# Graph attention and routed experts: the sloped sum of scores goes through PSUM, statistics stand between the leaky steps

## The chip, the cores and the metric

The kernel runs on one core of a Trainium2 chip. The metric is the time of one execution on the device in microseconds (us); lower is better. Engines: PE (TensorE), DVE (VectorE), ACT (ScalarE), POOL (GpSimd) and SP (SyncE, which only issues DMAs here).

## The reference, cut to what matters

`x` is 32 graphs of 256 nodes with 128 features, `adj` a sparse 0/1 matrix per graph. First comes graph attention with a residual, then a top-2 mixture of eight experts with a residual.

```python
h = einsum('bnd,od->bno', layernorm(x), W)
e = (h @ a_left)[:, :, None] + (h @ a_right)[:, None, :]
e = where(e > 0, e, 0.2 * e)              # the leaky step
e = where(adj == 0, -1e9, e)
x = x + einsum('bij,bjd->bid', softmax(e, -1), h)
xf = layernorm(x)
top_w, top_i = top_k(xf @ Wg + bg, 2)     # softmax of top_w gives the weights
x = x + sum over e of w_e * (gelu(xf @ W1[e] + b1[e]) @ W2[e] + b2[e])
```

## The kernel before

**Batches.** The attention stage takes the 32 graphs in NB = 8 batches of G = 4 graphs. A graph has GT = 2 row tiles of 128 rows, so a batch has BT = 8 tiles, and the scores of a batch lie in the SBUF tile `S`, [128, 8, 256] in float32. The engines run side by side, each through a queue of its own in program order, with semaphores between them. Their function `batch(i, j, l, more)` interleaves three batches: the scores of batch i, the residual and second layer norm of batch j = i - 1, and the routing of batch l = i - 2.

**Scores.** For batch i, DVE writes the mask into `S` (`mask`, L825: -1e30 where `adj` is 0). `right_scores` (L833) adds the right scores, which PE left in PSUM (`AR`), and takes the row maxima. `row_maxima` (L842, L843) makes `negm`, the negative of the leaky maximum. ACT's `add_left` (L434) adds the left score of each row to `S` in place, one ACTIVATE per tile, and signals `s_sum` for each graph g. DVE's `leaky(i, g)` (L849) then computes max(0.2 * S, S) for both tiles of a graph in one instruction and signals `s_leaky`. ACT's `probs` (L441) takes the exponential, PE's `turn_probs` (L619) transposes it into one of the two PSUM banks `PT`, ACT's `turned_probs` (L423) copies it out, PE's `attend` (L628) multiplies it with `h`, and DVE's `residual` (L855) adds the result to `X`.

**The order on DVE in one batch.** The residual of two graphs of j; masks 0 and 1; `right_scores` 0 and 1; masks 2 and 3; the choice of experts for l; the other residuals; `right_scores` 2 and 3; `destinations(l)`; `row_maxima(i)`; `rows(l)` (L918 to L920, which completes the rows that POOL scatters and signals `s_pack`); `statistics(1, j)` (eight BN_STATS, L791); the four leaky steps; `factors` (the variance and a chain of Newton steps for 1/sqrt, L800 to L814); `second_norm` (L862). In batch 0 and batch 1 DVE also runs `statistics(0, i + 2)` behind `row_maxima`, and there is no `rows`.

**The order on ACT around the change.** `scaled_weights` (L484); `add_left(i)`, all eight tiles; `second_pack(l)` (L462); then `probs` of the four graphs with `turned_probs` between them.

**POOL.** For each batch of rows: eight scatters by indirect DMA (L369) of the first choices, once `s_pack` is there; `low_weights` (L378), two subtractions over [128, 512] that split the weights of one expert; eight more scatters for the second choices. `low_weights(0)` runs ahead of all of them, once ACT's `scaled_weights(0)` is done. When every scatter has landed, the expert stage begins: SP loads sorted rows, PE, ACT and DVE run 71 tiles of experts, POOL scatters their outputs. Last, the outputs are gathered and added to `X`.

**PSUM.** The two banks `PT` hold the transposed probabilities and, in `turn_second`, the transposes of the second norm.

Of the kernel before, what the change touches and what calls it, by code (L numbers as in the profile page):

```python
# [21 lines left out]
ALU = mybir.AluOpType  # L22
ACT = mybir.ActivationFunctionType
# [3 lines left out]
P = 128  # L27
EPS = 1e-5
SLOPE = 0.2
# [6 lines left out]
def graph_moe(nc, x, adj, W, a, Wg, bg, W1, b1, W2, b2, out):  # L36
    B, N, D = x.shape
# [3 lines left out]
    GT = N // P  # L41
    G = 4
    BT = G * GT
# [28 lines left out]
    with ExitStack() as ctx:  # L72
        def sb(name, shape, dt=F32):
            return ctx.enter_context(nc.sbuf_tensor(name, shape, dt))

        def sem(name):
            return ctx.enter_context(nc.semaphore(name))
# [34 lines left out]
        scale = sb("scale", [P, 4])  # L112
# [4 lines left out]
        S = sb("S", [P, BT, N])  # L117
# [9 lines left out]
        h_sb = sb("h_sb", [P, G, GT, D + 1])  # L127
        pT = sb("pT", [P, G, 2 * N])
        rmax = sb("rmax", [P, BT])
        nsum = sb("nsum", [P, BT])  # L130
        negm = sb("negm", [P, BT])
        psum_p = sb("psum_p", [P, BT])
        rsum = sb("rsum", [P, BT])

# [67 lines left out]
        s_leaky = sem("s_leaky")  # L202
# [47 lines left out]
        PT = [bank[3], bank[4]]  # L250
# [151 lines left out]
        def _(act):  # L402
# [27 lines left out]
            def add_left(i):  # L430
                act.wait_ge(s_negm, i + 1)
                for g in range(G):
                    for t in range(g * GT, (g + 1) * GT):
                        last = act.activation(S[:, t, :], S[:, t, :], ACT.Identity,  # L434
                                              bias=h_sb[:, g, t % GT, D:])
                    last.then_inc(s_sum, 1)

            def probs(i, g):
# [140 lines left out]
        def _(pe):  # L579
# [33 lines left out]
            def turn_probs(j, g):  # L613
                pe.wait_ge(s_p, j * G + (g + 1))
                if g >= 2:
                    pe.wait_ge(s_pts, j * G + (g - 1))
                for n in range(GT):
                    for t in range(GT):
                        last = pe.transpose(PT[g % 2][:, n * N + t * P:n * N + (t + 1) * P],  # L619
                                            S[:, g * GT + t, n * P:(n + 1) * P], ident[:, :])  # L620
                last.then_inc(s_pt, 1)
# [131 lines left out]
        def _(dve):  # L753
# [83 lines left out]
            def row_maxima(i):  # L837

                left = h_sb[:, :, :, D].rearrange("p g t -> p (g t)")
                dve.wait_ge(s_s, i * G + G)  # L840
                dve.wait_ge(s_h, i * G + G)
                att(dve.scalar_tensor_tensor(nsum[:, :], rmax[:, :], -1.0, left, ALU.mult, ALU.subtract))  # L842
                dve.scalar_tensor_tensor(negm[:, :], nsum[:, :], SLOPE, nsum[:, :], ALU.mult, ALU.min  # L843
                                         ).then_inc(s_negm, 1)

            def leaky(i, g):
                dve.wait_ge(s_sum, i * G + (g + 1))
                both = S[:, g * GT:(g + 1) * GT, :]
                dve.scalar_tensor_tensor(both, both, SLOPE, both, ALU.mult, ALU.max).then_inc(s_leaky, 1)  # L849

            def residual(j, g):
                dve.wait_ge(s_av, j * G + (g + 1))
# [59 lines left out]
            def rows(l):  # L912
                pack, target = packs[l % 2], targets[l % 2]

                hi = pack[:, 0, :, 0:D // 2].bitcast(F16)
                lo = pack[:, 0, :, D // 2:D].bitcast(F16)
                dve.wait_ge(s_phi, l + 1)
                dve.scalar_tensor_tensor(lo, xn2[:, :, :], X_SCALE, hi, ALU.mult, ALU.subtract)  # L918
                dve.tensor_copy(pack[:, :, :, D].bitcast(U32), y_row[:, :, bass.ds(l * BT, BT)])
                dve.tensor_copy(target[:, :, :], target_f[:, :, :]).then_inc(s_pack, 1)  # L920
# [22 lines left out]
            def batch(i, j, l, more, weights=False, shared=True):  # L943


                if l is not None:
                    rout.begin(l * ROUT)
                if j is not None:
                    dve.wait_ge(s_p, j * G + G)
                    att(dve.reciprocal(rsum[:, :], psum_p[:, :]))  # L950
                    residual(j, 0)
                    residual(j, 1)
                if i is not None:
                    for g in range(G if l is None else 2):
                        mask(i, j, g)
                    if weights:
                        dve.wait_ge(s_x, 32)
                        last = statistics(0, 1)
                        dve.wait_ge(s_xn, Q)
                        factors([0], last)  # L960
                        norm.begin(2 * NORM)
                        link(dve.tensor_reduce(wmax[:, 2:3], b1T[:, 0:E * C], AX, ALU.max,
                                               apply_absolute_value=True), s_v)
                        dve.tensor_copy(wmax[:, 3:4], wmax[:, 2:3])
                        maximum(0, w1f, s_w1)
                    right_scores(i, 0)
                    right_scores(i, 1)
                    if l is not None:
                        mask(i, j, 2)
                        mask(i, j, 3)  # L970
                    if weights:
                        maximum(1, w2f, s_w2).then_inc(s_amax, 1)
                if l is not None:
                    first_choice(l, i + 2 if more else None)
                    second_choice(l)
                if j is not None:
                    residual(j, 2)
                    residual(j, 3)
                if l is not None:
                    picks_total(l)  # L980
                if i is not None:
                    right_scores(i, 2)
                    right_scores(i, 3)
                if l is not None:
                    destinations(l)
                if i is not None:
                    row_maxima(i)
                if more and l is None:
                    dve.wait_ge(s_x, i * 16 + 48)
                    dve.sem_inc(s_vturn, 1)  # L990
                    last = statistics(0, i + 2)
                if l is not None:
                    rows(l)
                if j is not None:
                    dve.wait_ge(s_x1, j * G + G)
                    dve.sem_inc(s_vturn, 1)
                    last = statistics(1, j)
                if i is not None:
                    for g in range(G):
                        leaky(i, g)  # L1000
                if weights:
                    scales()
                if more:
                    dve.wait_ge(s_xn, i * Q + 2 * Q)
                if more or j is not None:
                    factors(([0] if more else []) + ([1] if j is not None else []), last)
                if j is not None:
                    second_norm(j, shared)
# [138 lines left out]
```

## Time and profile before

| what | us |
|---|---|
| median of 3 runs | 540.3 |
| lowest and highest run | 539.95 and 541.15 |
| the profiled execution's own time | 540.64 |
| its span | 538.9 |
| busy in the span: DVE | 436.1 |
| busy in the span: PE | 334.7 |
| busy in the span: POOL | 317.3 |
| busy in the span: ACT | 312.4 |

A trace row is an instruction or a group of them: when it starts, how long it takes, the engine, the line of the kernel, what it writes and reads, and in brackets how long the engine stood idle before it and what released it. The attention stage runs from the start to about 270 us, the experts from there to about 500 us, and the rest adds the outputs. Neighbouring instructions on DVE and ACT overlap by their first and last parts, so what an instruction costs its engine is the distance to the next start, not its duration.

### The profile page before, as it was taken

The page shows a single profiled execution, that of the slowest core. Times are in us where ns is not written, and L with a number is a line of the kernel's source. Part 1 is how long each engine was busy: PE and PEld are TensorE (multiplying, and loading weights), DVE is VectorE, ACT ScalarE, POOL GpSimd, SP SyncE. Part 2 cuts the span into 40 slices and gives each one's busy share as a digit, 9 for nine tenths or more (in the row PEclk, how much of TensorE's full clock was granted, in tenths as well). Part 3 has the DMA queues.
Part 4 walks back from the last instruction along what each step waited for, and adds up shares of the span by engine and source line. Part 5 has one row for each costly group of instructions (what it writes and reads, how often), then busy time and mean ns, then how long its engine had stood idle before and what let it go on. Part 6 is the DMA issues. An engine that isn't in the chain of part 4 may idle for free.

```text
span 538.9 us, 12316 instructions
## 1 busy us (share of the span) xinstructions
PE 334.7 (62%) x3465; PEld 306.5 (57%) x3465; DVE 436.1 (81%) x1304; ACT 312.4 (58%) x713; POOL 317.3 (59%) x302
## 2 busy tenths in 40 slices
PE   1646839393939485230029999999999999910000
PEld 1535739392938474230018999999999999910000
DVE  5988999989998889868009999998999999910897
ACT  3478888788888958311017767776776777600000
POOL 2000128787878788886723777777777777774000
PEclk9768797788879787755559999999999999975555
DMA  8963041424223111111425655554454443112996
GB/s 264 320 154 119 0 123 42 157 58 143 89 75 114 50 44 47 44 44 49 127 50 72 109 100 106 109 105 98 94 92 96 95 84 75 51 42 78 334 345 181
DMA packets 115313, 58.98 MB, mean 109 GB/s; under 512 B 63995, under 2 KB 108960, under 8 KB 115252
## 3 DMA queue, kind: packets, MB, share of 16 engines
q1 hardware_dynamic: 97872, 36.63, 28.8%
q0 software_dynamic: 8640, 16.87, 10.5%
q10 hardware_dynamic: 8740, 4.72, 2.9%
q8 instruction: 32, 0.52, 0.4%
q14 instruction: 29, 0.24, 0.2%
HBM read 25.85 MB, written 23.94 MB: 92 GB/s over the span
## 4 chain that ended last, share of the span: by engine, by line
POOL 51%; issue 29%; DVE 5%; DMA 5%; SPq 3%; PE 2%; ACT 2%; DVEq 1%; POOLq 1%; ACTq 0%
POOL expert_rows L369 25%; POOL expert_out L392 22%; DVE X L1116 4%; DMA X<-in_x_dram 3%; SPq L290 2%; POOL w1l L378 2%; POOL w2l L378 2%; DMA wf<-expert_out 1%; DVEq L1116 1%; POOLq L392 1%; PE bank L619 1%; ACT xn L412 1%; PE bank L628 1%; SPq L286 1%; SPq L284 1%
## 5 line engine op out<-in xcount | busy, mean ns | idle before, releaser
L392 POOL DMA_INDIRECT expert_out<-y_sb,tag x142 | 158.0, 1113 | 60.9 <-issue 42.7
L562 ACT ACTIVATE S<-bank,b1T,inv 128x256 f32<-128x256 f32 x284 | 137.4, 564 | 82.4 <-PE bank L723 82.2
L737 PE MATMUL bank<-w2h,adj_sb 128*128 x568 | 100.2, 219 | 1.3 <-DVE hl L1087 1.2
L738 PE MATMUL bank<-w2l,adj_sb 128*128 x568 | 99.8, 219 | 0.0
L739 PE MATMUL bank<-w2h,hl 128*128 x568 | 99.8, 219 | 0.0
L721 PE MATMUL bank<-xT,w1h 128*128 128x256 f16 x284 | 78.4, 276 | 31.9 <-DMA xT<-expert_rows 31.9
L1087 DVE SCALAR_TENSOR_TENSOR hl<-S,scale,adj_sb 128x1024 f16<-128x1024 f32 x71 | 91.2, 1284 | 2.5
L1085 DVE TENSOR_SCALAR adj_sb<-S,scale 128x1024 f16<-128x1024 f32 x71 | 61.9, 872 | 35.2 <-ACT S L562 32.5
L369 POOL DMA_INDIRECT expert_rows<-pack_even,target_even x64 | 68.7, 1074 | 36.3 <-issue 18.3
L369 POOL DMA_INDIRECT expert_rows<-pack_odd,target_odd x64 | 68.4, 1069 | 23.0 <-issue 20.0
L723 PE MATMUL bank<-xT,w1l 128*128 128x256 f16 x284 | 78.3, 276 | 0.0
L722 PE MATMUL bank<-xT,w1h 128*128 128x256 f16 x284 | 78.3, 276 | 0.0
L619 PE MATMUL bank<-ident,S 128*128 128x128 f32 x128 | 28.8, 378 | 58.2 <-ACT S L441 58.2
L737 PEld LDWEIGHTS bank<-w2h,adj_sb 128*128 128x128 f16 x568 | 55.5, 98 | 3.6 <-issue 2.6
L619 PEld LDWEIGHTS bank<-ident,S 128*128 128x128 f32 x128 | 21.4, 196 | 62.5 <-ACT S L441 62.5
L1116 DVE SCALAR_TENSOR_TENSOR X<-wf,wts,X 128x128 f32 x128 | 35.3, 347 | 26.1 <-DMA wf<-expert_out 23.1
L738 PEld LDWEIGHTS bank<-w2l,adj_sb 128*128 128x128 f16 x568 | 55.5, 98 | 1.5 <-issue 0.2
L739 PEld LDWEIGHTS bank<-w2h,hl 128*128 128x128 f16 x568 | 55.5, 98 | 0.0
L721 PEld LDWEIGHTS bank<-xT,w1h 128*128 x284 | 28.1, 99 | 34.7 <-issue 32.0
L628 PE MATMUL bank<-h_sb,pT 128*128 128x128 f32 x256 | 46.1, 347 | 0.6 <-DVE rmax L833 0.6
L628 PEld LDWEIGHTS bank<-h_sb,pT 128*128 128x128 f32 x256 | 42.8, 257 | 1.8 <-issue 1.0
L1096 DVE SCALAR_TENSOR_TENSOR y_sb<-bank,inv,b_rep 128x256 f32<-128x256 f32 x71 | 33.9, 478 | 1.8 <-PE bank L739 1.2
(147 smaller groups left out, 678.0 us busy)
## 6 DMA issues: line engine op xcount, KB each, us to landing
adj_sb<-in_adj_dram SPq DMA_DIRECT2D x8, 1024.0 KB
wf<-expert_out SPq DMA_DIRECT2D x32, 256.0 KB, 5.8
X<-in_x_dram SPq DMA_DIRECT2D x8, 512.0 KB, 7.8
out_dram<-X ACTq DMA_DIRECT2D x16, 256.0 KB, 5.8
expert_out<-y_sb,tag POOLq DMA_INDIRECT x142
wf<-in_L_ffn_W_dram SPq DMA_DIRECT2D x1, 2048.0 KB, 12.8
xT<-expert_rows SPq DMA_TRANSPOSE x71
tag<-expert_rows SPq DMA_DIRECT2D x71, 1.0 KB
```

The lines of the kernel that those rows point to most:

```text
L369: pool.indirect_dma_start(rows_d[:, :], bass.IndirectOffsetOnAxis(ap=targets[b % 2][:, c, t:t + 1], axis=0), packs[b % 2][:, c, t, :], Non ...
L392: pool.indirect_dma_start(y_d[:, :], bass.IndirectOffsetOnAxis(ap=tag[:, s % TS, half, :].bitcast(U32), axis=0), y_sb[:, s % YR, half * P: ...
L562: ins = act.activation(hid[:, k, c * T:(c + 1) * T], Z[k][c // 2][:, (c % 2) * T:(c % 2 + 1) * T], ACT.Gelu, bias=b1T[:, bass.ds(e * C + c ...
L628: last = pe.matmul(AR[g % 2][:, t * P:(t + 1) * P], pT[:, g, n * N + t * P:n * N + (t + 1) * P], h_sb[:, g, n, 0:D], start=(n == 0), stop= ...
L721: pe.matmul(z, hi, xT[:, s % XS, 0:T], start=True, stop=False)
L722: pe.matmul(z, hi, xT[:, s % XS, T:2 * T], start=False, stop=False)
L723: last = pe.matmul(z, lo, xT[:, s % XS, 0:T], start=False, stop=True)
L737: pe.matmul(y, hh[:, u % 4, at], hi, start=(c == 0), stop=False)
L738: pe.matmul(y, hh[:, u % 4, at], lo, start=False, stop=False)
L739: last = pe.matmul(y, hl[:, u % 4, at], hi, start=False, stop=(c == C - 1))
L1087: dve.scalar_tensor_tensor(hl[:, k, :], hid[:, s % 2, :], scale[:, 2:3], hh[:, k, :], ALU.mult, ALU.subtract).then_inc(s_split, 1)
L1116: last = dve.scalar_tensor_tensor(xt, yf[:, k, c, t, :], wts[:, c, bass.ds(q * FT + t, 1)], xt, ALU.mult, ALU.add)
```

## The change

`add_left` no longer writes back to `S`. It computes 0.2 * S + 0.2 * left and writes it to the PSUM bank `PT[g % 2]`; `S` keeps the sum without the left score. The new tile `left_low` holds 0.2 * left and is made by one small DVE instruction in `row_maxima`. The leaky step is one instruction per tile of 256 columns instead of one per graph of 512: (S + left) max PT. Since there are two banks, ACT waits before graphs 2 and 3 for leaky steps 0 and 1, and PE's transposes of graphs 0 and 1 wait for leaky steps 2 and 3, which read the same banks. In DVE's order, leaky steps 0 and 1 now stand ahead of `statistics(1, j)`, and 2 and 3 behind it.

```diff
--- before.py
+++ after.py
@@ -129,6 +129,7 @@
         rmax = sb("rmax", [P, BT])
         nsum = sb("nsum", [P, BT])
         negm = sb("negm", [P, BT])
+        left_low = sb("left_low", [P, BT])
         psum_p = sb("psum_p", [P, BT])
         rsum = sb("rsum", [P, BT])
 
@@ -430,9 +431,11 @@
             def add_left(i):
                 act.wait_ge(s_negm, i + 1)
                 for g in range(G):
-                    for t in range(g * GT, (g + 1) * GT):
-                        last = act.activation(S[:, t, :], S[:, t, :], ACT.Identity,
-                                              bias=h_sb[:, g, t % GT, D:])
+                    if g >= 2:
+                        act.wait_ge(s_leaky, i * G + (g - 1))
+                    for t in range(GT):
+                        last = act.activation(PT[g % 2][:, t * N:(t + 1) * N], S[:, g * GT + t, :], ACT.Identity,
+                                              bias=left_low[:, g * GT + t:g * GT + t + 1], scale=SLOPE)
                     last.then_inc(s_sum, 1)
 
             def probs(i, g):
@@ -614,6 +617,8 @@
                 pe.wait_ge(s_p, j * G + (g + 1))
                 if g >= 2:
                     pe.wait_ge(s_pts, j * G + (g - 1))
+                else:
+                    pe.wait_ge(s_leaky, j * G + (g + 3))
                 for n in range(GT):
                     for t in range(GT):
                         last = pe.transpose(PT[g % 2][:, n * N + t * P:n * N + (t + 1) * P],
@@ -840,13 +845,17 @@
                 dve.wait_ge(s_s, i * G + G)
                 dve.wait_ge(s_h, i * G + G)
                 att(dve.scalar_tensor_tensor(nsum[:, :], rmax[:, :], -1.0, left, ALU.mult, ALU.subtract))
+                dve.tensor_scalar(left_low[:, :], left, SLOPE, None, ALU.mult)
                 dve.scalar_tensor_tensor(negm[:, :], nsum[:, :], SLOPE, nsum[:, :], ALU.mult, ALU.min
                                          ).then_inc(s_negm, 1)
 
             def leaky(i, g):
                 dve.wait_ge(s_sum, i * G + (g + 1))
-                both = S[:, g * GT:(g + 1) * GT, :]
-                dve.scalar_tensor_tensor(both, both, SLOPE, both, ALU.mult, ALU.max).then_inc(s_leaky, 1)
+                for t in range(GT):
+                    one = S[:, g * GT + t, :]
+                    last = dve.scalar_tensor_tensor(one, one, h_sb[:, g, t, D:], PT[g % 2][:, t * N:(t + 1) * N],
+                                                    ALU.add, ALU.max)
+                last.then_inc(s_leaky, 1)
 
             def residual(j, g):
                 dve.wait_ge(s_av, j * G + (g + 1))
@@ -991,13 +1000,16 @@
                     last = statistics(0, i + 2)
                 if l is not None:
                     rows(l)
+                if i is not None:
+                    leaky(i, 0)
+                    leaky(i, 1)
                 if j is not None:
                     dve.wait_ge(s_x1, j * G + G)
                     dve.sem_inc(s_vturn, 1)
                     last = statistics(1, j)
                 if i is not None:
-                    for g in range(G):
-                        leaky(i, g)
+                    leaky(i, 2)
+                    leaky(i, 3)
                 if weights:
                     scales()
                 if more:
```

## Rows read from the trace of the kernel before

**Rows 1.** The page, chain that ended last: share by engine
```profile
POOL 51%; issue 29%; DVE 5%; DMA 5%; SPq 3%; PE 2%; ACT 2%; DVEq 1%; POOLq 1%; ACTq 0%
```

**Rows 2.** Timeline, POOL: start us, us, engine, line, operation, [idle before]
```profile
140.37 0.96 POOL L369 DMA_INDIRECT expert_rows<-pack_even,target_even  x1 [0.30 <-issue]
...
155.11 0.96 POOL L369 DMA_INDIRECT expert_rows<-pack_odd,target_odd  x1 [1.48 <-DVE target_odd L920]
...
156.37 3.23 POOL L369 DMA_INDIRECT expert_rows<-pack_odd,target_odd  x1 [0.30 <-issue]
...
167.20 1.18 POOL L378 TENSOR_TENSOR w1l<-wf,w1h 128x512 f16<-128x512 f32 x1
...
168.31 1.17 POOL L378 TENSOR_TENSOR w2l<-wf,w2h 128x512 f16<-128x512 f32 x1
...
205.41 0.95 POOL L369 DMA_INDIRECT expert_rows<-pack_odd,target_odd  x1 [0.31 <-issue]
...
206.66 2.54 POOL L369 DMA_INDIRECT expert_rows<-pack_odd,target_odd  x1 [0.30 <-issue]
...
230.66 0.96 POOL L369 DMA_INDIRECT expert_rows<-pack_even,target_even  x1 [0.30 <-issue]
...
269.94 0.95 POOL L369 DMA_INDIRECT expert_rows<-pack_odd,target_odd  x1 [0.30 <-issue]
```

**Rows 3.** Timeline, DVE, batches 4 to 7
```profile
140.21 0.40 DVE L833 CUSTOM_DVE_ANT_0 S<-S,bank 128x256 f32<-128x256 f32 x1
...
154.66 0.17 DVE L920 CAST target_odd<-target_f 128x16 uint32<-128x16 f32 x1
...
156.29 2.48 DVE L849 SCALAR_TENSOR_TENSOR S<-S 128x512 f32<-128x512 f32 x4
...
165.25 0.90 DVE L825 TENSOR_SCALAR S<-adj_sb 128x512 f32<-128x512 int32 x2
...
166.62 0.42 DVE L833 CUSTOM_DVE_ANT_0 S<-S,bank 128x256 f32<-128x256 f32 x1 [0.47 <-PE bank L610]
...
168.19 1.93 DVE L825 TENSOR_SCALAR S<-adj_sb 128x512 f32<-128x512 int32 x2
...
189.58 0.75 DVE L825 TENSOR_SCALAR S<-adj_sb 128x512 f32<-128x512 int32 x2
...
204.26 0.17 DVE L920 CAST target_odd<-target_f 128x16 uint32<-128x16 f32 x1
...
247.04 0.17 DVE L920 CAST target_odd<-target_f 128x16 uint32<-128x16 f32 x1
```

**Rows 4.** Groups by line: form, count, busy us, mean ns, idle before
```profile
L833 DVE CUSTOM_DVE_ANT_0 S<-S,bank 128x256 f32<-128x256 f32 x64 | 24.1, 417 | 6.1 <-issue 2.4 <-PE bank L610 1.9 <-DVE picks_before L899 1.3
...
L849 DVE SCALAR_TENSOR_TENSOR S<-S 128x512 f32<-128x512 f32 x32 | 19.9, 684 | 0.0
...
L434 ACT ACTIVATE S<-S,h_sb 128x256 f32<-128x256 f32 x64 | 26.4, 494 | 4.0 <-DVE negm L843 3.9
...
L1096 DVE SCALAR_TENSOR_TENSOR y_sb<-bank,inv,b_rep 128x256 f32<-128x256 f32 x71 | 33.9, 478 | 1.8 <-PE bank L739 1.2
...
L562 ACT ACTIVATE S<-bank,b1T,inv 128x256 f32<-128x256 f32 x284 | 137.4, 564 | 82.4 <-PE bank L723 82.2
```

**Rows 5.** Timeline, all engines, batches 0 and 1
```profile
34.29 0.51 ACT L441 ACTIVATE S<-S,negm 128x256 f32<-128x256 f32 x1 [0.41 <-DVE S L849]
...
41.55 0.61 DVE L855 SCALAR_TENSOR_TENSOR X<-bank,rsum,X 128x128 f32<-128x128 f32 x2 [0.15 <-PE bank L628]
...
49.90 3.19 DVE L791 BATCH_NORM_STATS2 stats<-X 128x6 f32<-128x128 f32 x16
...
51.44 3.29 ACT L434 ACTIVATE S<-S,h_sb 128x256 f32<-128x256 f32 x8
...
58.60 1.15 POOL L378 TENSOR_TENSOR w1l<-wf,w1h 128x512 f16<-128x512 f32 x1 [29.29 <-issue]
...
58.70 1.09 DVE L811 TENSOR_TENSOR newton<-newton,rstd 128x16 f32<-128x16 f32 x1
```

## The prediction

> **What bounds the kernel now.** I read the chain that ended last first: GpSimd (POOL) holds half of it, and DVE, ACT and PE hold a few per cent each [rows 1]. The change lies in the attention stage, so the next view is POOL in order of time. There it issues sixteen scatters for each batch of eight row tiles and two subtractions of weights between the eighth and the ninth. (A batch of scatters carries the number of its rows; the rows of batch 3 are made while DVE works on the scores of batch 5.) The scatters of batch 3 begin at 155.11, right after DVE's last instruction of `rows` (L920 at 154.66): POOL had waited for DVE. In batch 5 it begins at 205.41 although L920 stood at 204.26; by the 0.45 us of batch 3 it could have begun at 204.71, so POOL is 0.70 us late. From there on it never waits again: the last scatter starts at 269.94, while DVE had its last rows ready at 247.04 [rows 2, 3]. So the end of the stage is set by **DVE up to `rows(5)`, and by POOL's own work after it**. The expert stage starts when the last scatter has landed; I take it as moved and not changed.
>
> Two collisions lie in this. The second scatter of a batch takes 3.23 us beside the four L849 (leaky step, two operands from SBUF) that start at 156.29; in batch 5 it takes 2.54. After the last attention batch, where no leaky step runs, the second scatter takes 0.96 (230.66) [rows 2]. So I read **2.27 us lost on POOL per batch to the leaky step**. The reverse: the masks (L825) take 0.90 us for two at 165.25, and 0.75 at 189.58, but 1.93 at 168.19, until 0.64 us after POOL's subtractions end (168.31 + 1.17) [rows 2, 3].
>
> **The leaky step itself.** Out go four L849, 0.684 us each. Their group lasts 2.48 us, so they start 0.60 us apart and hold DVE for 2.40. In come eight of 256 elements that read one operand from PSUM. No row has just this form. The nearest is L1096, the same operation with 256 columns, a pointer and one PSUM operand: 0.478 us [rows 4]. With the overlap of 0.085 that L849 shows (0.684 less 0.60), they start 0.39 apart: 3.15 in all. The cheap end is L833 (0.417: 2.65 in all); the dear end is a full 0.478 each (3.8). I take L1096: **0.75 us more on DVE per batch**, between 0.25 and 1.4. `left_low` is a row of the kind of L920 (0.17, less the overlap): 0.1, ahead of `rows`. So each batch costs DVE 0.85 us if nothing hides it.
>
> The Trainium skill, "VectorE: DVE Perf Modes", section on the TRN2 errata, charges VectorE a larger fixed cost for a PSUM source (120 cycles against 58) and advises tiles of 512 elements or more so that the fixed part is paid less often. That speaks against both halves of this edit, and the rows agree in size: 0.478 for 256 elements against 0.684 for 512 [rows 4]. By the page's formula the eight would cost about 3.1 us and the four 2.4, the same difference as from the rows.
>
> **ACT's addition into PSUM.** Eight ACTIVATEs take 3.29 us (L434), 0.40 apart. No row shows ACT writing PSUM. One side is that it costs what it does now; the dear side is L562, which reads PSUM at 0.564 against 0.494 (L434), 0.07 more each; a gain of as much again below isn't excluded [rows 4, 5]. I take no change. New is the wait: groups 2 and 3 wait for leaky steps 0 and 1, and behind them in ACT's queue stand `second_pack` and all of `probs`. In a batch from 2 on, leaky 0 starts just after L920, so ACT finishes its additions, by the same spacings, about 0.5 us later than now and PE starts its transposes by as much later. That is less than DVE's own 0.75, so where DVE waited for PE (0.47 us at 166.62) the wait gets shorter, not longer [rows 3]. PE's new wait on leaky 2 (3 for the second group) ends before the exponentials that it needs anyway.
>
> **Batches 3 to 7: the collision moves.** The new leaky step has one SBUF operand and one from PSUM, like L833. Beside L833 at 140.21 a scatter takes its 0.96, and L833 itself keeps 0.42 beside POOL [rows 2 to 4]. So I expect the second scatter at 0.96, and the subtractions 2.27 us earlier. Counted from L920 (154.66): they lie at 12.5 to 14.8 before the change and at 10.3 to 12.55 after it. Mask 0 starts at 10.6 before and at 11.35 after, so **it is masks 0 and 1 that are caught**: done at 12.55 + 0.55 = 13.1; four L833 with what stands between them take 1.57 (166.62 to 168.19): 14.7; masks 2 and 3, now free, 0.75 less the overlap: 15.35. Before the change the same point lies at 168.19 + 1.93 - 0.09 - 154.66 = 15.37. The 0.75 of the leaky step is thus paid by the mask wait that goes. What is left is `left_low`; by the same working batch 3, where POOL comes a little later, gives about +0.4 and the others -0.1 to +0.05. Sum over five batches: **+0.3**.
>
> **Batches 0 and 1: nothing hides it.** In batch 0 ACT is ready early and waits for the first leaky step (34.29, 0.41 idle). The old one starts 0.68 ahead of that, at 33.6; the new leaky 0 ends at 33.6 + 0.39 + 0.48 = 34.5, four additions follow at 0.40, and `probs` starts at 36.1: 1.8 later. DVE is only 1.05 later, but at 41.55 it waits for PE's product of these probabilities, so it takes the whole **1.8**. In batch 1 ACT begins its additions only at 51.44, held by its own queue; the old leaky step stood behind sixteen statistics (from 49.90, 3.19 us), the new one behind eight. Statistics end at 51.55, the first pair of additions at 52.33: DVE waits 0.8, and 0.85 comes on top: **1.7**. POOL's first subtractions (58.60) hold L811 at 58.70 for 1.09, and the next as well. POOL's start follows ACT's scaled weights; if it moves with ACT by 1.8 they hit the same chain, worth -0.2 [rows 5].
>
> **The sum.** `rows(5)` comes 1.8 + 1.7 - 0.2 + 0.1 + 0.3 = 3.7 us later. POOL then starts with it and is no longer 0.70 late, and the second scatter of batch 5 gives back 2.54 - 0.96 = 1.58. After that its own work is as before. 3.7 - 0.70 - 1.58 = **+1.4 us**. The profiled execution took 540.64 us (span 538.9); the median of the runs is 540.3, so I forecast 541.7. What counts as a change here is 0.2% (1.1 us): below 539.2 or above 541.4.
>
> **Rivals.**
> 1. *The scatter stays slow.* The Trainium skill, "SBUF — State Buffer", section "Who interferes with whom", has a two-input operation contend only with a GpSimd instruction that reads SBUF, and infers that descriptor generation isn't held up by `tensor_tensor`. By it the 3.23 us might belong to something else. In this kernel: nothing is given back by the scatters, and masks 2 and 3 stay caught up to 14.8, so a batch costs DVE only its 0.1. POOL keeps its pace and is late by what `rows(3)` is late: 1.8 + 1.7 - 0.2 + 0.3 = +3.6. If each of the two bursts of the new leaky step holds a scatter, POOL loses some 0.8 more in each of four batches: +6.8. That is 543.9 to 547.1. Against it: 0.96 wherever no leaky step runs. 0.12.
> 2. *The early delay is smaller* (the end on the other side). If POOL's first subtractions keep their time, they fall beside statistics and PSUM readers, and the two stretched Newton steps (0.92 each) are free: -1.6. If the PE chain of batch 0 runs at the higher clock it absorbs 0.75, since DVE's own delay is 1.05. The first alone gives 540.1, no change; both give 539.3; with the leaky step at L833's price 538.6. It decides once `rows(5)` is less than 1.2 us late. For it: POOL's 58.60 comes 7.2 us after ACT has left its scaled weights for the additions (51.44), which no row explains. 0.12 for faster, 0.22 for no change.
> 3. *The chain over ACT and PE becomes the bound.* If an addition into PSUM is spaced 0.47, ACT is 0.3 later in each batch, batch 0 and 1 grow by 0.5 and DVE's waits for PE stay: 542.5 to 543. 0.14.
> 4. *It takes nothing away.* The waits of DVE in the stage that the edit could shorten are not there: DVE reaches the old leaky steps without idling [rows 3]. So no overlap is won by putting the statistics between them; that is in the sum and gets no chance of its own.
>
> The forecast as it stands has 0.40, a third of it below 541.4.
>
> **How the numbers follow.** Slower: rivals 1 and 3 (0.26) and most of the forecast's own (0.27): 0.53. Same: 0.22 and 0.13: 0.35. Faster 0.12. The range leaves out the far ends of rivals 1 and 2: 539.3 to 544.0.
>
> **What would show it.** The second scatter at 0.96 in batches 0 to 5. L825 long at masks 0 and 1 and not at 2 and 3. The new leaky rows near 478 ns. DVE idle before the first leaky step of batch 1, ACT idle inside its additions. L920 of batch 5 near 208 and the last scatter near 271.3. I am wrong if L920 of batch 0 is less than 2.5 us later, or if the scatters stay stretched.

## The result and the profile after

The changed kernel takes 546.5 us (median of 4 runs, 545.83 to 546.93) beside 540.7 for the kernel before on the same chip: ratio **1.0107 [1.0089, 1.0125]**. The forecast was 541.7 and the range ended at 544.0. The sign was right and the size four times too small: +1.4 was forecast and +5.8 measured. The profiled execution took 546.62, with a span of 544.9; before it was 540.64. Line numbers after the change stand one to nine higher: L370 is the old L369 (scatter), L379 the old L378 (subtraction), L929 the old L920 (the last of `rows`), L871 the old L862 (second layer norm), L864 the old L855 (residual), L830 the old L825 (mask), L856 the leaky step, L437 the addition.

The chain that ended last, on the page, by engine:

```profile
POOL 49%; issue 31%; DVE 5%; DMA 5%; PE 4%; SPq 3%; ACT 2%; DVEq 1%; POOLq 1%; ACTq 0%
```

POOL still holds half of it [rows 1]. Next, POOL in order of time (start, duration, line, what it writes and reads, idle before):

```profile
115.96 1.17 POOL L379 TENSOR_TENSOR w1l<-wf,w1h 128x512 f16<-128x512 f32 x1
...
133.50 0.96 POOL L370 DMA_INDIRECT expert_rows<-pack_even,target_even  x1 [5.04 <-DVE target_even L929]
134.76 0.96 POOL L370 DMA_INDIRECT expert_rows<-pack_even,target_even  x1 [0.30 <-issue]
...
143.31 1.17 POOL L379 TENSOR_TENSOR w1l<-wf,w1h 128x512 f16<-128x512 f32 x1
...
212.21 0.95 POOL L370 DMA_INDIRECT expert_rows<-pack_odd,target_odd  x1 [2.61 <-DVE target_odd L929]
...
235.22 0.95 POOL L370 DMA_INDIRECT expert_rows<-pack_even,target_even  x1 [0.85 <-DVE target_even L929]
...
278.74 0.96 POOL L370 DMA_INDIRECT expert_rows<-pack_odd,target_odd  x1 [0.30 <-issue]
```

The second scatter (134.76) is back to 0.96 from the 3.23 of [rows 2]. But POOL now stands idle 5.04 us before batch 2 and 4.93 before batch 3, where it had been 1.48 [rows 2], and it waits for DVE even at batch 6 (235.22). It has gained time that it can't use: DVE is the late one. The last scatter starts at 278.74. Before the change it was this row:

```profile
272.46 0.95 POOL L369 DMA_INDIRECT expert_rows<-pack_odd,target_odd  x1 [0.30 <-issue]
```

That is 6.3 later, which is the whole loss (546.62 - 540.64 = 6.0). (The prediction calls 269.94 the last scatter. That is one of the scatters ahead of it; as the sum is a difference, it doesn't change.) So the question is what made DVE's rows late:

```profile
79.74 0.17 DVE L929 CAST target_even<-target_f 128x16 uint32<-128x16 f32 x1
...
105.70 0.17 DVE L929 CAST target_odd<-target_f 128x16 uint32<-128x16 f32 x1
...
114.68 3.64 DVE L871 TENSOR_SCALAR xn<-X,mv,rstd 128x128 f32<-128x128 f32 x4 [0.25 <-DVE shift L819]
...
142.03 3.65 DVE L871 TENSOR_SCALAR xn<-X,mv,rstd 128x128 f32<-128x128 f32 x4 [0.25 <-DVE shift L819]
...
146.86 0.75 DVE L830 TENSOR_SCALAR S<-adj_sb 128x512 f32<-128x512 int32 x2
...
149.01 0.91 DVE L830 TENSOR_SCALAR S<-adj_sb 128x512 f32<-128x512 int32 x2
...
195.20 1.11 DVE L871 TENSOR_SCALAR xn<-X,mv,rstd 128x128 f32<-128x128 f32 x4 [0.15 <-DVE shift L819]
...
197.66 2.55 DVE L830 TENSOR_SCALAR S<-adj_sb 128x512 f32<-128x512 int32 x2
...
211.77 0.17 DVE L929 CAST target_odd<-target_f 128x16 uint32<-128x16 f32 x1
```

`rows(5)` comes at 211.77 against 204.26 [rows 3]: 7.5 us later, where 3.7 was forecast. Row by row against the trace of before, L929 is later by 2.88 (batch 0), 2.84, 4.24, 5.63, 7.64, 7.51 (batch 5). So 2.9 are lost before the first rows, and 1.4, 1.4 and 2.0 in three later batches; the batch on either side of these loses nothing.

In those three batches the four L871 take 3.65 us, and the masks are free (0.75, 0.91). Before the change the second norm took 1.11:

```profile
162.89 1.11 DVE L862 TENSOR_SCALAR xn<-X,mv,rstd 128x128 f32<-128x128 f32 x4 [0.25 <-DVE shift L814]
```

POOL's subtractions run from 143.31 to 145.58, and L871 ends at 145.68. **It is the second layer norm that is held, not the masks.** Where the second norm ends 1.0 us ahead of the subtractions (batch i = 7: 195.20 + 1.11, and 197.31), L871 takes 1.11, the masks are caught (2.55), and nothing is lost. That the time goes to these rows shows in the groups by line (form, count, busy us, mean ns, idle before):

```profile
L437 ACT ACTIVATE bank<-S,left_low 128x256 f32<-128x256 f32 x64 | 26.7, 463 | 8.3 <-DVE negm L849 4.2 <-DVE S L856 4.0
...
L856 DVE SCALAR_TENSOR_TENSOR S<-S,h_sb,bank 128x256 f32<-128x256 f32 x64 | 26.4, 475 | 0.7 <-ACT bank L437 0.7
...
L871 DVE TENSOR_SCALAR xn<-X,mv,rstd 128x128 f32<-128x128 f32 x40 | 21.4, 609 | 1.7 <-DVE shift L819 1.7
...
L830 DVE TENSOR_SCALAR S<-adj_sb 128x512 f32<-128x512 int32 x32 | 15.7, 536 | 0.0
```

L871 costs 21.4 us where the old L862 cost 11.0; the masks cost 4.2 less (19.9 before). The sizes of the edit itself came as forecast: L856 lasts 475 ns, and L437 lasts 463.

Last, batches 0 and 1, first on ACT and then on DVE:

```profile
33.90 1.67 ACT L437 ACTIVATE bank<-S,left_low 128x256 f32<-128x256 f32 x4 [1.61 <-DVE S L856]
```

```profile
42.76 0.61 DVE L864 SCALAR_TENSOR_TENSOR X<-bank,rsum,X 128x128 f32<-128x128 f32 x2 [0.95 <-PE bank L633]
...
53.53 1.67 DVE L856 SCALAR_TENSOR_TENSOR S<-S,h_sb,bank 128x256 f32<-128x256 f32 x4 [0.50 <-ACT bank L437]
...
58.23 1.16 DVE L805 BATCH_NORM_AGGREGATE mv<-stats 128x2 f32<-128x6 f32 x16
...
60.05 1.07 DVE L815 TENSOR_TENSOR newton<-rstd,mv 128x16 f32<-128x16 f32 x1
```

ACT waits 1.61 us inside its additions for the first leaky step, and the four then start (1.67 - 0.46) / 3 = 0.40 apart. The residual that waits for PE starts at 42.76 against 41.55 [rows 5], 1.2 later, in an execution whose statistics had started 0.58 earlier (31.44 against 32.02, when X landed): 1.8 as worked out. At the end of batch 1 (L805) the delay is 58.23 - 55.40 = 2.8, and two Newton steps are stretched as before.

### The profile page after: what moved, and what is told of

It reads as the page before. It is cut to its first block, busy times and chain, and to the rows that moved or that the text cites. A ratio compares the mean times of both kernels' runs of the same rounds, so it can differ in the third digit from the quotient of the medians.

```text
span 544.9 us, 12372 instructions
## 1 busy us (share of the span) xinstructions
PE 331.9 (61%) x3465; PEld 304.2 (56%) x3465; DVE 443.6 (81%) x1344; ACT 314.5 (58%) x713; POOL 304.7 (56%) x302
## 3 DMA queue, kind: packets, MB, share of 16 engines
q0 software_dynamic: 8640, 16.87, 10.3%
## 4 chain that ended last, share of the span: by engine, by line
POOL 49%; issue 31%; DVE 5%; DMA 5%; PE 4%; SPq 3%; ACT 2%; DVEq 1%; POOLq 1%; ACTq 0%
POOL expert_rows L370 23%; POOL expert_out L393 23%; DVE X L1128 4%; DMA X<-in_x_dram 3%; SPq L291 2%; POOL w1l L379 2%; POOL w2l L379 2%; DVEq L1128 1%; POOLq L393 1%; PE bank L624 1%; ACT xn L413 1%; PE bank L633 1%; SPq L285 1%; DMA wf<-expert_out 1%; SPq L287 1%
## 5 line engine op out<-in xcount | busy, mean ns | idle before, releaser
L370 POOL DMA_INDIRECT expert_rows<-pack_even,target_even x64 | 62.7, 980 | 46.1 <-DVE target_even L929 28.4
L370 POOL DMA_INDIRECT expert_rows<-pack_odd,target_odd x64 | 61.9, 968 | 30.7 <-issue 19.7
L633 PE MATMUL bank<-h_sb,pT 128*128 128x128 f32 x256 | 44.4, 337 | 0.6 <-DVE rmax L838 0.6
L633 PEld LDWEIGHTS bank<-h_sb,pT 128*128 128x128 f32 x256 | 41.2, 248 | 2.0 <-issue 1.0
```

The source lines that it names most:

```text
L370: pool.indirect_dma_start(rows_d[:, :], bass.IndirectOffsetOnAxis(ap=targets[b % 2][:, c, t:t + 1], axis=0), packs[b % 2][:, c, t, :], Non ...
L633: last = pe.matmul(AR[g % 2][:, t * P:(t + 1) * P], pT[:, g, n * N + t * P:n * N + (t + 1) * P], h_sb[:, g, n, 0:D], start=(n == 0), stop= ...
```

## The experiments

The theory from the trace (theory A in the expectations of the first runs): the loss after batch 1 comes from the place of POOL's two subtractions; while they run, some of DVE's instructions are held and others are not, and the price is the part of the subtractions beside which DVE has nothing to run that isn't held. The rivals (theory B there): that the new form (PSUM, more instructions, more waits) costs in itself, or that the order does.

### POOL's subtractions ahead of all sixteen scatters

```diff
+                pool.wait_ge(s_pack, b + 1)
+                if b + 1 < NB:
+                    low_weights(b + 1)
                 scatter(b, 0, s_pack)
-                if b + 1 < NB:
-                    low_weights(b + 1)
                 scatter(b, 1, s_pack2)
```

> The changed kernel, with POOL's two subtractions of a batch moved ahead of its sixteen scatters (behind s_pack), so that they run beside the statistics and the new leaky steps. Theory A (POOL's subtractions hold up DVE's xn2 rows, L871, and masks): no L871 and no mask is long any more, L929 of batch 5 comes near 204.7 (before 204.3, changed kernel 211.8), the time is near 539, between 538 and 541. Theory B (the extra time is the longer chain over ACT and PE and the longer leaky step, and the long L871 only fills a wait): 545 to 547, with DVE waiting for PE instead.

Measured 539.63 us, ratio to the kernel before **0.9975 [0.9956, 0.9994]**. POOL and DVE in this kernel (lines are one higher):

```profile
156.32 1.15 POOL L379 TENSOR_TENSOR w1l<-wf,w1h 128x512 f16<-128x512 f32 x1 [3.36 <-DVE target_odd L930]
```

```profile
156.02 1.65 DVE L857 SCALAR_TENSOR_TENSOR S<-S,h_sb,bank 128x256 f32<-128x256 f32 x4
...
164.99 1.14 DVE L872 TENSOR_SCALAR xn<-X,mv,rstd 128x128 f32<-128x128 f32 x4 [0.25 <-DVE shift L820]
...
204.84 0.17 DVE L930 CAST target_odd<-target_f 128x16 uint32<-128x16 f32 x1
```

The subtractions now run beside the leaky steps, which have one operand in SBUF and keep their 1.65 for four; the masks behind take 0.76 for two. Nothing is held. `rows(5)` comes at 204.84 instead of 211.77: 6.9 us, by one edit on POOL's queue alone. The same edit brings `rows(5)` forward in the kernel before as well, by 204.26 - 201.60 = 2.7 us (shown below), so 4.3 of the 6.9 belong to the change. That is the size of the loss after batch 1 (7.5 - 2.9 = 4.6), and with the long L871 gone the collision is shown as its cause.

### The subtractions later by a wait, or by one scatter

First, POOL waits for the second norm ahead of the subtractions, then for nothing new but one more scatter ahead of them:

```diff
                 scatter(b, 0, s_pack)
                 if b + 1 < NB:
+                    pool.wait_ge(s_xn2[0 if b + 1 < NB - 2 else 1], b + 2)
                     low_weights(b + 1)
```

> The changed kernel, where POOL waits for DVE's first half of xn2 of the batch before its subtractions; they can then not catch L871, and start at nearly the same time as before. Theory A: the masks 0 and 1 are caught in place of L871, which costs a batch nothing against the kernel before, as the prediction had it; L929 of batch 5 near 207, time 540.5 to 542. Theory B: 545 to 547.

Measured 542.65, ratio 1.0035 [1.0022, 1.0047], a little above the expected band. `rows(5)` stands at 207.22, where near 207 was expected. L872 is almost free (1.29), and the masks are held in its place (1.86).

```diff
                 for t in range(BT):
+                    if c == 1 and t == 1 and b + 1 < NB:
+                        low_weights(b + 1)
                     pool.indirect_dma_start(
                 ...
                 scatter(b, 0, s_pack)
-                if b + 1 < NB:
-                    low_weights(b + 1)
                 scatter(b, 1, s_pack2)
```

> The changed kernel with POOL's subtractions one scatter later (1.26 us). L871 is then free, and masks 0 and 1 are caught, until 13.8 us after L929: by the same working as in the prediction the point behind masks 2 and 3 lies at 16.6 and not at 15.4, so a batch loses 1.2 us in place of the 1.4 of the changed kernel, in all of batches 3 to 7: 545 to 548. If only a hit on L871 costs, and masks in place of it cost nothing: 541 to 543.

Measured 546.21, ratio 1.0100 [1.0067, 1.0132], inside the expected band. DVE and POOL with the wait:

```profile
140.41 1.29 DVE L872 TENSOR_SCALAR xn<-X,mv,rstd 128x128 f32<-128x128 f32 x4 [0.25 <-DVE shift L820]
...
142.80 1.86 DVE L831 TENSOR_SCALAR S<-adj_sb 128x512 f32<-128x512 int32 x2
```

```profile
141.92 1.16 POOL L379 TENSOR_TENSOR w1l<-wf,w1h 128x512 f16<-128x512 f32 x1 [0.24 <-DVE xn L872]
```

And one scatter later:

```profile
132.72 0.17 DVE L929 CAST target_even<-target_f 128x16 uint32<-128x16 f32 x1
...
144.07 3.07 DVE L830 TENSOR_SCALAR S<-adj_sb 128x512 f32<-128x512 int32 x2
...
148.43 0.76 DVE L830 TENSOR_SCALAR S<-adj_sb 128x512 f32<-128x512 int32 x2
```

```profile
144.23 1.17 POOL L381 TENSOR_TENSOR w1l<-wf,w1h 128x512 f16<-128x512 f32 x1
```

With the wait, mask rows 2 and 3 stand at 145.95 (0.75). One measure compares them: the end of masks 2 and 3 counted from L929 of the same batch (batch 2; start + duration - 0.09 - L929). Before the change it is 15.37, by the rows of batch 3 (15.4 to 15.5 in all five batches). After it, 149.01 + 0.91 - 0.09 - 133.05 = **16.78**. With the wait, 145.95 + 0.75 - 0.09 - 131.44 = 15.17, and that batch loses nothing: this is the case that the prediction had worked out, at 15.35. With one scatter more, 148.43 + 0.76 - 0.09 - 132.72 = **16.38**.

So there are three cases. If the subtractions catch the second norm or start with masks 0 and 1, DVE stands for nearly their whole length: 3.65 - 1.11 = 2.5 us in the changed kernel, 3.07 - 0.75 = 2.3 with one scatter more. If they start a little ahead of reciprocal and residuals, these run beside the first of them, and the masks wait only for the rest: 1.86 - 0.75 = 1.1. Before the change `right_scores` ran beside them in the same way, and masks 2 and 3 waited 1.93 - 0.75 = 1.2 in batch 3 [rows 3], 1.0 to 1.9 in the five batches.

The 1.4 that a batch loses (16.78 - 15.37) is the sum of four parts, here from batch 2 after the change and batch 3 before it. The second norm starts 0.75 later after L929 (8.98 against 8.23), by the dearer leaky step. From it to masks 0 and 1 DVE takes 2.5 longer (4.83 against 2.36), by the hold. From there to masks 2 and 3 it takes 0.8 less (2.15 against 2.94), mostly because its wait of 0.47 for PE is gone. Masks 2 and 3 take 1.0 less (0.91 against 1.93). So the dearer leaky step is paid in these batches too, and what the masks give back would have covered it if the second norm had not been held. A shift of POOL of 0.22 us behind L929 (10.26 to 10.48, with the wait) or of one scatter (1.26 us) decides which instruction is caught.

### The weights first in the kernel before

```diff
+                pool.wait_ge(s_pack, b + 1)
+                if b + 1 < NB:
+                    low_weights(b + 1)
                 scatter(b, 0, s_pack)
-                if b + 1 < NB:
-                    low_weights(b + 1)
                 scatter(b, 1, s_pack2)
```

> The kernel before, with POOL's subtractions ahead of the sixteen scatters. The masks are free (0.7 to 1.9 us less per batch), but the old leaky step (two SBUF operands) now meets the subtractions: it waits about 1.1 us per batch, and the first scatter waits for it. POOL's length per batch stays, so Theory A gives 539.5 to 541.5, about as before. If the old leaky step isn't held up by the subtractions: 538 or less.

Measured **536.52, ratio 0.9922 [0.9892, 0.9951]**: faster than both kernels, and below the band of the theory that has the leaky step held.

```profile
153.52 3.36 DVE L850 SCALAR_TENSOR_TENSOR S<-S 128x512 f32<-128x512 f32 x4
...
165.53 0.75 DVE L826 TENSOR_SCALAR S<-adj_sb 128x512 f32<-128x512 int32 x2
```

```profile
152.27 1.15 POOL L378 TENSOR_TENSOR w1l<-wf,w1h 128x512 f16<-128x512 f32 x1 [1.41 <-DVE target_odd L921]
...
154.69 1.25 POOL L369 DMA_INDIRECT expert_rows<-pack_odd,target_odd  x1 [0.15 <-issue]
156.24 1.47 POOL L369 DMA_INDIRECT expert_rows<-pack_odd,target_odd  x1 [0.30 <-issue]
```

The old leaky step is held by the subtractions (3.36 against 2.48, +0.9), as that theory had it. But the first subtraction lies beside the statistics, which aren't held (L850 starts 1.63 after L921, as in [rows 3]); two scatters lose 0.3 and 0.5 instead of one that loses 2.27; and the masks are free. The end of masks 2 and 3 is at 165.53 + 0.75 - 0.09 - 151.89 = 14.30, against 15.37 before. In the changed kernel with this order it is 169.47 + 0.92 - 0.09 - 155.94 = 14.36, the same. Against that kernel this one has its rows 2.9 us earlier in batch 0 (76.97 and 79.83) and 3.2 in batch 5 (201.60 and 204.84). So in this order the change costs 3.1 us (539.63 against 536.52) instead of 5.8, and nearly all of it lies in batches 0 and 1. This doesn't show that the dearer leaky step costs nothing later on: here the old one is itself held by 0.9 us, about as much as the new one costs more by the forecast (0.85 a batch).

### Each half of the change alone

The order alone, with the old leaky step and addition:

```diff
+                    leaky(i, 0)
+                    leaky(i, 1)
                     ...
                     last = statistics(1, j)
-                    for g in range(G):
-                        leaky(i, g)
+                    leaky(i, 2)
+                    leaky(i, 3)
```

> The kernel before with the placement alone: two of the old leaky groups (512 columns, two SBUF operands) ahead of the statistics, two behind. DVE's own work is unchanged; in batch 1 it waits some 0.4 us for ACT's first additions. The masks 2 and 3 are caught as in the kernel before, and both pairs of leaky steps hold a scatter. If the placement costs nothing by itself: 540.5 to 542. If it moves DVE against POOL so that L862 is caught: above 544.

Measured 546.26, ratio 1.0094 [1.0070, 1.0119]; missed by more than 4 us.

```profile
136.37 1.87 POOL L369 DMA_INDIRECT expert_rows<-pack_even,target_even  x1 [0.30 <-issue]
...
144.58 1.17 POOL L378 TENSOR_TENSOR w1l<-wf,w1h 128x512 f16<-128x512 f32 x1
```

```profile
133.21 0.17 DVE L920 CAST target_even<-target_f 128x16 uint32<-128x16 f32 x1
...
143.83 3.32 DVE L825 TENSOR_SCALAR S<-adj_sb 128x512 f32<-128x512 int32 x2
...
148.44 0.75 DVE L825 TENSOR_SCALAR S<-adj_sb 128x512 f32<-128x512 int32 x2
```

Two short leaky groups hold two scatters by 0.2 and 0.9, not one by 2.27. So POOL comes to its subtractions 11.37 us after L920 instead of 12.5, and masks 0 and 1 are caught for most of them (3.32 - 0.75 = 2.6): the end of masks 2 and 3 is at 148.44 + 0.75 - 0.09 - 133.21 = 15.89, 0.5 later than before. But `rows(5)` is 6.7 us late (210.93). Of this, 2.3 are there at batch 0 already, where X landed late in this execution (the statistics that wait for it start at 33.89, before at 32.02). Of the 4.4 that follow, the ends of masks 2 and 3 account for 1.1: they come 0.6, 0.3, 0.5 and 0.8 later in four batches and 1.2 earlier in the last. Another 2.8 lie ahead of the last four right scores in batches 1 and 2, where DVE stands idle 0.44 + 1.32 and 0.69 + 1.32 us, and before the change 0.22 + 0.26 and 0.22 + 0.25. In batch 2:

```profile
154.17 1.22 PE L610 MATMUL bank<-xnT,wr_rep 128*128 128x256 f32 x2 [3.29 <-DVE X L855]
```

```profile
157.79 0.42 DVE L833 CUSTOM_DVE_ANT_0 S<-S,bank 128x256 f32<-128x256 f32 x1 [1.32 <-issue]
```

The same two matmuls took 0.70 before the change (149.18), at a granted clock of 1.00 from 149 to 152. Here PE had stood idle for 3.29 us ahead of them, against 1.43 there, and the granted clock is 0.54 from 154 to 156 and 0.61 from 156 to 158, that is mostly the lower of the two levels (1.2 GHz). So the collision is there in the rows, but most of what this execution loses after batch 0 goes to DVE's waits for a slower PE. How the median of ten runs (543.87 to 549.30) divides between the two is open.

The new form alone (ACT into PSUM, DVE's eight instructions), statistics ahead of all leaky steps as before:

```diff
-                if i is not None:
-                    leaky(i, 0)
-                    leaky(i, 1)
                     ...
                     last = statistics(1, j)
                 if i is not None:
-                    leaky(i, 2)
-                    leaky(i, 3)
+                    for g in range(G):
+                        leaky(i, g)
```

> The changed kernel with the statistics back ahead of all four leaky groups; the PSUM form stays. Both groups of ACT's additions that wait for a bank now come 1.5 us later, and DVE waits 0.2 to 0.3 us inside the leaky steps. Theory A: L871 stays caught, as DVE's place against POOL hardly moves; 546.5 to 549, with new waits of DVE for PE in the residuals or right scores. If the placement had itself been the cost: below 545.

Measured 551.99, ratio 1.0199 [1.0181, 1.0218]: above the expected band, and the worst of all. L871 is held here too (3.65 to 3.70 for four). To see what the form costs without that collision, the same with the subtractions ahead of all scatters, by the edit shown first:

> The changed kernel with the statistics back ahead of the leaky groups and with the subtractions ahead of the scatters: the PSUM form alone, without the collision. Against the run that had the changed kernel's own order and the subtractions first (539.6) it shows what the placement is worth by itself: DVE waits 0.2 us for ACT in each batch and ACT is 1.5 us later, so DVE waits more for PE: 541 to 544. If the 5.5 us that the placement was worth with the subtractions in their old place were all its own: 545.

Measured 547.97, ratio 1.0120 [1.0081, 1.0159]; missed by 3 us or more. (The rows below are of an execution of 551.16, 3.2 above the median.) The residual's group in this kernel:

```profile
L865 DVE SCALAR_TENSOR_TENSOR X<-bank,rsum,X 128x128 f32<-128x128 f32 x64 | 18.7, 345 | 7.6 <-PE bank L634 7.3
```

and in the changed kernel with the weights first:

```profile
L865 DVE SCALAR_TENSOR_TENSOR X<-bank,rsum,X 128x128 f32<-128x128 f32 x64 | 18.3, 344 | 1.5 <-PE bank L634 1.2
```

DVE waits 7.3 us for `attend` (L634) instead of 1.2, and 3.0 for the right scores (L614) instead of 1.2. ACT can write graphs 2 and 3 only when leaky steps 0 and 1 have freed the banks; with those behind the statistics, exponentials and PE follow later, past the slack that DVE had. `rows(5)` is at 215.27 against 204.84. So **the placement is what makes the form bearable** (548.0 against 539.6), and the two can't be added up from one alone. The placement with the old step and the subtractions first was not run.

### The step split in SBUF

Does the scatter lose its 2.27 to the long instructions or to their operands? The old step, cut in eight, both operands in SBUF:

```diff
-                both = S[:, g * GT:(g + 1) * GT, :]
-                dve.scalar_tensor_tensor(both, both, SLOPE, both, ALU.mult, ALU.max).then_inc(s_leaky, 1)
+                for t in range(GT):
+                    one = S[:, g * GT + t, :]
+                    last = dve.scalar_tensor_tensor(one, one, SLOPE, one, ALU.mult, ALU.max)
+                last.then_inc(s_leaky, 1)
```

> The kernel before with each leaky step cut into two of 256 columns, both operands still in SBUF. It separates the operand in PSUM from the size. If two SBUF operands are what holds the scatter, the second scatter of a batch stays above 3 us, and the masks 2 and 3 stay caught; the pieces start about 0.34 apart (0.3 us more per batch), of which the masks' wait hides most: 541 to 542. If the 512 columns were what held it, the second scatter falls to near 1 us and L862 or masks 0 and 1 are caught as in the changed kernel: 544 or more.

Measured 544.58, ratio 1.0067 [1.0042, 1.0091].

```profile
131.69 3.51 POOL L369 DMA_INDIRECT expert_rows<-pack_even,target_even  x1 [0.30 <-issue]
```

```profile
131.61 2.75 DVE L850 SCALAR_TENSOR_TENSOR S<-S 128x256 f32<-128x256 f32 x8
...
143.10 2.61 DVE L825 TENSOR_SCALAR S<-adj_sb 128x512 f32<-128x512 int32 x2
```

The scatter stays long, and grows by 0.28 where the group grows by 0.27. It is the two SBUF operands that hold it; seven gaps between instructions don't let it through. The time is 2.6 us above the band. `rows(5)` is 2.1 late (206.31): 1.2 by the ends of masks 2 and 3, since POOL, held longer, ends its subtractions later and the masks wait as much longer, and 0.9 by an idle time of 1.18 instead of 0.26 ahead of the last two right scores of batch 1 (126.68), again with a granted clock of 0.53 from 126 to 128. The rest of the 3.9 us is not explained.

### The change from batch 2 on

Batches 0 and 1 keep the old addition, the old step and the old order; the five functions branch on the batch (DVE's order shown):

```diff
-                if i is not None:
+                if i is not None and i >= 2:
                     leaky(i, 0)
                     leaky(i, 1)
                     ...
                 if i is not None:
-                    leaky(i, 2)
-                    leaky(i, 3)
+                    for g in range(0 if i < 2 else 2, G):
+                        leaky(i, g)
```

With the weights first:

> The change only from batch 2 on (batches 0 and 1 keep ACT's sum in SBUF, DVE's old step and the old order), with the weights and both subtractions ahead of the 16 scatters. Against the kernel with the whole change and the same Pool order (539.6 us, its first row batch at 79.83 and batch 5 at 204.84). Theory A, that what the change still costs without the collision is lost in batches 0 and 1 alone: first row batch near 77, batch 5 near 201.8, time near 536.7 (535.5 to 538), level with the kernel before in that Pool order (536.5). Theory B, that the start is won back by a wait later on and the dearer leaky step of every batch costs by itself: batch 5 at 204 or later, time 539 to 541.

And with POOL's order unchanged:

> The change only from batch 2 on, POOL's order as it was. Theory A, the loss is in two parts, batches 0 and 1 (2.9 us) and the caught second norm of batches 4 to 6 (4.5 us): first row batch near 77, batch 5 near 208.9, xn2 groups of 3.64 us still in batches 4 to 6, time near 543.6 (542.5 to 545). Theory B, the early loss moves the later work into the collision and both go together: batch 5 below 206.5, xn2 groups back at 1.1 us, time 541.5 or less.

Measured 537.45 and 545.08, beside 541.91 for the kernel before on this chip: ratios **0.9920 [0.9903, 0.9936]** and 1.0069 [1.0043, 1.0095]. `rows(5)` in the first and in the second, and a second norm of the second:

```profile
201.99 0.17 DVE L941 CAST target_odd<-target_f 128x16 uint32<-128x16 f32 x1
```

```profile
138.87 3.65 DVE L882 TENSOR_SCALAR xn<-X,mv,rstd 128x128 f32<-128x128 f32 x4 [0.25 <-DVE shift L825]
...
209.45 0.17 DVE L940 CAST target_odd<-target_f 128x16 uint32<-128x16 f32 x1
```

Theory A of these two runs in both: 201.99 where 201.8 was expected (B: 204 or later), and 209.45 where 208.9 was, with L882 still held. The second time is 0.1 above its band; this chip was 1.2 us slower for the kernel before too. The first equals, by its ratio, the kernel before with the weights first (0.9922). The two losses are thus separate: some 2.3 to 2.9 us in batches 0 and 1, and the rest comes and goes with the held L882.

## Why the prediction was wrong

1. **The bound** (DVE up to `rows(5)`, then POOL): right in kind. It moved a batch further than worked out, since POOL waits for DVE at batch 6 as well: 5.82 at 235.22 instead of 6.80 - 1.59 = 5.21. The second norm is held once more ahead of those rows (219.93: 4.74 for eight, 2.14 before).
2. **The leaky step**, 0.478 us each by L1096: 0.475, four in 1.65, so 0.39 apart. Right. **ACT into PSUM at no change**: 463 ns instead of 494, at the same spacing of 0.40. Right.
3. **The second scatter at 0.96**: right in all six batches. Rival 1 falls.
4. **Batches 0 and 1**: +3.3 forecast, 2.9 measured at the first rows, with 0.58 of an earlier start in it. The terms 1.8 and 1.7 came out at 1.8 and 58.23 - 55.40 - 1.21 = 1.6, the idle time of 0.5 before leaky 0 of batch 1 included. Only the stretched Newton steps were no gain: they came again at 60.05. That also answers rival 2: POOL's first subtractions moved with ACT, from 58.60 to 59.94, and PE's chain absorbed nothing. From ACT's first exponential to the residual that waits it is 42.76 - 35.51 = 7.25, before 41.55 - 34.29 = 7.26. Rival 3 falls with the spacing of 0.40, where it had 0.47.
5. **"Batches 3 to 7: the collision moves"** is the step that failed. The time of the subtractions was right to 0.05: 115.96 - 105.70 = 10.26 after L929, where 10.3 was worked out. What lay there was not. I set only mask 0 (11.35) against them and never asked what DVE does from 10.1 to 11.35: the tail of the second norm, then reciprocal and residuals. By DVE's own times of this trace, L871 would end at 114.68 + 1.11 = 115.79, 0.17 us ahead of the recorded start of the subtraction, and it was held all the same, for 2.5 us where 1.0 of the masks was worked out. Where POOL was made to wait for L871, the masks were caught as forecast, and the batch came out at 15.17 for 15.35: the price of that case was right, and the choice of the instruction caught was wrong. So the term was +0.3 over five batches and measured 1.40 + 1.39 + 2.01 - 0.04 - 0.13 = **+4.6**. The rest of the sum held: 7.5 - 0.7 - 1.6 = 5.2, and 1.1 came on top, 0.6 by POOL's wait at batch 6 and 0.5 inside that batch.
6. **The range** had no case for it. Of the rivals, each moved the collision or its price by a little; none asked for the other instruction that may be caught. The earlier POOL was booked as a gain of 2.27 us and its new neighbour was looked for by one row only.

## What to carry to other kernels

When an edit shifts a queue in time, list every instruction of the other engine near the window that it moves to, with a margin (an end 0.17 us ahead was caught, one 0.65 ahead was not), and price each as if it were the one caught, by how much of the window has nothing else beside it. Where two engines hold each other, fix the short, heavy operation by order beside work that isn't held, instead of leaving it to drift: that alone was worth 0.8% on the old kernel, and turned the changed one from 1.1% slower to 0.25% faster. And don't add up the halves of a change: placement alone gave +0.9%, form alone +2.0%, both together +1.1%. A run of one half brings its own side effects, as the slower PE in the placement alone.

## What the runs showed of the hardware

The last two of the held L871, which need 0.6 us otherwise. It is the fourth, from 115.46, that is stretched (2.87 instead of 0.35); the three before it are not.

```profile
115.20 3.12 DVE L871 TENSOR_SCALAR xn<-X,mv,rstd 128x128 f32<-128x128 f32 x2
```

- A TENSOR_SCALAR of 128 columns that reads one tile from SBUF is held for both subtractions back to back (until 118.32, they end at 118.23), while the two-operand Newton steps at 60.05 and 61.15 are held one at a time, 1.07 and 1.08, beside subtractions at 59.94 and 61.06 of 1.15 each. The Trainium skill, "SBUF — State Buffer", "Who interferes with whom", says that `tensor_scalar` can enter a mode that takes the port pair shared with GpSimd, and that one of the two engines then fully blocks until the other is done; the row at 115.20 agrees with the blocking. The section lets the one that issues first win; by the recorded starts that was the fourth L871 (115.46 against 115.96), and it was the one that waited, so these rows don't show the order. With the rule on the mode the L871 would have been on the list of point 5.
- It is caught although the subtraction is recorded 0.17 us after its due end. With a gap of 0.65 (88.63 + 1.11, subtraction at 90.39) or of 1.0 (195.20 + 1.11, subtraction at 197.31) it isn't. So the hold seems to begin somewhat before the recorded start; where exactly is open.
- A scatter's issue is held by SCALAR_TENSOR_TENSOR with two SBUF operands until some 0.8 us after the last of them ends, whole (159.60 against 158.77) or in eight (135.20 against 134.36), and not by one with an operand from PSUM (0.96). The same section infers that `tensor_tensor` leaves descriptor generation alone; for this form the measurement decides otherwise.
- ACT writes PSUM in 463 ns where it took 494 into SBUF, but the next one starts no earlier (0.40 both): a shorter duration that is worth nothing.
- PE's two matmuls L610 took 1.22 us after 3.29 us of idle time, at a granted clock of 0.54, and 0.70 after 1.43 us of idle time, at 1.00. The slower pair cost DVE a second wait behind the first: 1.32 us ahead of the next pair of right scores. That the idle time is what made the clock fall was not tested.
